# Moving the layer-norm square of a feed-forward stage from GpSimd to VectorE

## The chip, the cores and the metric

The kernel runs on the eight cores of one Trainium2 chip, two batch elements to a core, with no exchange between cores. The metric is the device time in microseconds (us) of the slowest core. The engines are named as in the profile: PE (TensorE matmul), PEld (its weight loads), DVE (VectorE), ACT (ScalarE), POOL (GpSimd) and SP (SyncE, which only issues DMAs here).

## The reference

A macaron layer on x of shape 16 x 2048 x 1024: a feed-forward block at half weight, attention with 16 heads, and the same feed-forward block again. The feed-forward block is followed by a five-step spiking neuron.

```python
def _layernorm(x, axis=-1, eps=1e-5):
    m = jnp.mean(x, axis=axis, keepdims=True)
    v = jnp.var(x, axis=axis, keepdims=True)
    return (x - m) / jnp.sqrt(v + eps)

def _L0_ffn_ref(x, W_fc, W_proj):
    h = jnp.square(jax.nn.relu(jnp.einsum('bsd,fd->bsf', x, W_fc)))
    y = jnp.einsum('bsf,df->bsd', h, W_proj)
    def step(mem, _):                        # BETA 0.9, THRESHOLD 1, 5 steps
        reset = spike_fn(mem - THRESHOLD)
        mem_new = BETA * mem + y - reset * THRESHOLD
        return (mem_new, spike_fn(mem_new - THRESHOLD))
    _, spks = jax.lax.scan(step, jnp.zeros_like(y), None, length=NUM_STEPS)
    return jnp.sum(spks, axis=0) / NUM_STEPS

x = x + 0.5 * _L0_ffn_ref(_layernorm(x), W_fc, W_proj)
x = x + _L0_attn_ref(_layernorm(x), W_q, b_q, W_k, b_k, W_v, b_v, W_o, b_o)
x = x + 0.5 * _L0_ffn_ref(_layernorm(x), W_fc, W_proj)
```

## The kernel before

Activations lie transposed: features on partitions, positions along the free dimension. Three stages follow each other, with a barrier over all engines between them: `emit_ffn` with tag `f1`, `emit_attn`, and `emit_ffn` with tag `f3`. By the order in which the program is written, each engine gets a list of its own instructions, in-order; an instruction waits on semaphores for the other engines' results that it reads and for the readers of what it overwrites.

A feed-forward stage works through 16 tiles of 256 positions (`nt`: two batch elements of eight tiles). The whole tile of x is one 128 x 2048 fp32 buffer, `f1x` (three of them in turn; 8 feature blocks of 256 columns). Both weight matrices stay in SBUF in bf16. A tile takes eight rounds (r = 0 to 7): round r has 32 matmuls of the first layer (`h_mms(r)`) woven with 32 of the second for the round before (`y_mms(r-1)`), and then `relu_round(r)`, on ACT, clears the two PSUM banks that the first layer wrote.

Two other strands are woven into the rounds of tile i:

- **The spikes of tile i-1** (`spike_thunks`, 23 thunks, lines 670 to 715): `f1m` gets its first value, and then four times DVE updates the membrane (lines 684 and 689, 128 x 2048 fp32), ACT takes the sign into `f1xbf` (line 693), and DVE adds the sign to the count, for which the buffer `f1xsq` is lent (line 696). At the end DVE forms the output in `f1m` from the count (line 700), adds it to x (line 704), and SP stores x and loads a tile three further on. The thunks are dealt out after rounds 1 to 4; after round 4 those that are left all go out.
- **The layer norm of tile i+1** (`emit_ln_parts`): `stages[0]` in round 1 is eight matmuls that sum x (`a1_mms`); `stages[1]` after round 4 is the square of x into `f1xsq` (`a2_pre`); `stages[2]` in round 5 is eight matmuls that sum the square (`a2_mms`), woven into the first half of the round, the first behind four matmuls; `stages[3]` (`b_pre`) is a row of small DVE and ACT operations (lines 370 to 392); `stages[4]` to `stages[6]` spread mean and scale and write `f1lnx` (lines 405 to 416).

So `f1xsq` holds the spike count of tile i-1 until line 700 has read it, and the square of tile i+1 afterwards. In the first tile of a stage no spikes are pending, and its own layer norm was done ahead of the loop, with the square on ACT (line 354). The last tile has no next tile, so a stage has 15 squares on line 359. The layer norm of the attention stage takes its square on ACT too.

Of the kernel before, what the change touches and what calls it, by code (L numbers as in the profile page):

```python
# [239 lines left out]
def build_nc(S=S_FULL, detect_races=False, debug_outputs=False):  # L240
# [41 lines left out]
    kb = KB()  # L282
# [11 lines left out]
    with top:  # L294
# [45 lines left out]
        def emit_ln_parts(xt_t, xn, lnx_t, lnxn, xsq_t, xsqn,  # L340
# [11 lines left out]
            def a2_pre(eng="scalar"):  # L352
              if eng == "scalar":
                  kb.op("scalar", lambda e, a=xsq_t, b_=xt_t: e.activation(
                    a[:, 0:2048], b_[:, 0:2048], AF.Square),
                      reads=(xB,), writes=(xsqB,))
              else:
                  kb.op("gpsimd", lambda e, a=xsq_t, b_=xt_t:
                        e.tensor_tensor(  # L359
                    a[:, 0:2048], b_[:, 0:2048], b_[:, 0:2048], OP.mult),  # L360
                      reads=(xB,), writes=(xsqB,))
# [48 lines left out]
            def stage_c(d0=0, d1=8):  # L410
              for dk in range(d0, d1):
# [5 lines left out]
                      lnx_t[:, sl], tmp_t[:, sl], ab_t[:, 256:512],  # L417
                      OP.subtract), reads=(tmpB, abB), writes=(lnxB,))
            return a1_mms, a2_pre, a2_mms, b_pre, b_mms, \
                b_post, stage_c  # L420

        def emit_ffn(src_dram, dst_dram, first, tag):
# [8 lines left out]
            if first:  # L431
              with ExitStack() as st2:
# [3 lines left out]
                for dk in range(8):  # L436
# [6 lines left out]
                    eng = "vector" if dk % 2 == 0 else "scalar"  # L443
# [9 lines left out]
                for g in range(8):  # L453
# [7 lines left out]
                    eng = "vector" if g % 2 == 0 else "scalar"  # L461
# [62 lines left out]
            def ln_stages(i):  # L524
                par = i % 3
                lp = i % 2
                return emit_ln_parts(
                    x_in[par], f"{tag}x{par}",
                    lnx[:, lp * 2048:(lp + 1) * 2048], tag + f"lnx{lp}",
                    xsq, tag + "xsq", ab, tag + "ab",  # L530
                    rows, tag + "rw", mb, tag + "m")
# [9 lines left out]
            for i in range(nt):  # L541
# [7 lines left out]
                def h_mms(r):  # L549
                    out = []  # L550
                    lp = i % 2
                    lnxv = lnx[:, lp * 2048:(lp + 1) * 2048]
                    lnxB_i = B(tag + f"lnx{lp}")
                    for pair in range(2):
                        for dk in range(8):
                            for fr in (2 * pair, 2 * pair + 1):
                                fk = r * 4 + fr
                                pt, pc = PB[pair], (fr % 2) * 256
                                out.append((pt[:, pc:pc + 256],
                                            wfc[:, dk * F4 + fk * 128:  # L560
                                                dk * F4 + (fk + 1) * 128],
                                            lnxv[:, dk * 256:
                                                 (dk + 1) * 256],
                                            256, B(f"pb{pair}"),
                                            dk == 0 and fr % 2 == 0,
                                            dk == 7 and fr % 2 == 1,
                                            (B(tag + f"wfg{r}"), lnxB_i)))
                    return out

                def y_mms(r):  # L570
                    out = []
                    slot = r % 2
                    for fr in range(4):
                        fk = r * 4 + fr
                        for dk in range(8):
                            pt = PB[2 + dk // 2]
                            pc = (dk % 2) * 256
                            out.append((pt[:, pc:pc + 256],
                                        wpr[:, fk * D + dk * 128:
                                            fk * D + (dk + 1) * 128],  # L580
                                        h_sb[:, slot * 1024 + fr * 256:
                                             slot * 1024 + (fr + 1) * 256],
                                        256, B(f"pb{2 + dk // 2}"),
                                        r == 0 and fr == 0 and dk % 2 == 0,
                                        r == 7 and fr == 3 and dk % 2 == 1,
                                        (B(tag + f"wpr{r}"), hB[fr // 2])))
                    return out

                def emit_mms(a, bl, extra=(), pre=4, front=False):
                    merged = []  # L590
                    ia = ib = 0
                    for j in range(min(pre, len(a))):
                        merged.append(a[ia]); ia += 1
                    while ia < len(a) or ib < len(bl):
                        if ib < len(bl):
                            merged.append(bl[ib]); ib += 1
                        if ia < len(a):
                            merged.append(a[ia]); ia += 1
                    if extra:
                        span = len(merged) // 2 if front else len(merged)  # L600
                        step = max(1, span // len(extra))
                        woven, ei = [], 0
                        for j, m in enumerate(merged):
                            woven.append(m)
                            if ei < len(extra) and j % step == step - 1:
                                woven.append(extra[ei]); ei += 1
                        woven.extend(extra[ei:])
                        merged = woven
                    kb_mms(merged)

                def relu_round(r):
                    slot = r % 2
                    for pair in range(2):
                        dst = h_sb[:, slot * 1024 + pair * 512:
                                   slot * 1024 + (pair + 1) * 512]
                        kb.op("scalar", lambda e, a=dst, pair=pair:
                              e.activation(  # L617
                            a, PW[0][:, pair * 512:(pair + 1) * 512],
                            AF.Relu),
                            reads=(B(f"pb{pair}"),), writes=(hB[pair],))  # L620
                        kb.op("scalar", lambda e, a=dst: e.activation(
                            a, a, AF.Square),
                            reads=(hB[pair],), writes=(hB[pair],))

                stages = ln_stages(i + 1) if i + 1 < nt else None
                emit_mms(h_mms(0), [])
                relu_round(0)
                for r in range(1, 8):
                    extra = ()
                    if stages is not None:  # L630
                        if r == 1:
                            extra = stages[0]()
                        elif r == 5:
                            extra = stages[2]()
                        elif r == 6:
                            extra = stages[4]()
                    emit_mms(h_mms(r), y_mms(r - 1), extra,
                             front=(r in (5, 6)))
                    relu_round(r)
                    if pending_spike[0] and r <= 4:  # L640
                        k_n = max(1, -(-len(pending_spike[0]) // (5 - r)))
                        for t_ in pending_spike[0][:k_n]:
                            t_()
                        del pending_spike[0][:k_n]
                        if not pending_spike[0]:
                            pending_spike[0] = None
                    if stages is not None:
                        if r == 4:
                            stages[1]("gpsimd")
                        elif r == 5:  # L650
                            stages[3]()
                        elif r == 6:
                            stages[5]()
                            stages[6]()
# [77 lines left out]
        def emit_attn():  # L732
# [487 lines left out]
            for n in ("aq", "ak", "av", "ax0", "ax1", "alnx", "axbf",  # L1220
                      "axsq", "aab", "arw", "atmp", "abvb", "astg",
                      "astg0", "astg1"):
                del bufs[n]

        emit_ffn(d_xt, d_x1t, first=True, tag="f1")
        emit_attn()
        emit_ffn(d_x2t, d_out, first=False, tag="f3")

        with ExitStack() as semstack:
# [54 lines left out]
```

How the kernel before makes its waits and increments, by code:

```python
            def body(eng):  # L220
                for o in kb.eng[engname].ops:
                    for sem, val in o.waits:
                        eng.wait_ge(sem.h, val)
                    inst = o.fn(eng)
                    for sem, val in o.incs:
                        inst.then_inc(sem.h, val - sem._last)
                        sem._last = val
                for q, pool in kb.dma_sems.items():
                    if q == engname:
                        for dsem in pool:
                            if dsem.n > 0:
                                eng.wait_ge(dsem.h, dsem.n)
```

## Time and profile before

| | us |
|---|---|
| two runs | 5948.51 and 6120.0 (median 6034.26) |
| the profiled execution | 5945.54 |
| its span, slowest core (core 4) | 5944.0 |
| spans of the eight cores | 5926.2 to 5944.0 |
| busy in the span: PE, DVE, ACT, POOL | 3831.4, 2003.7, 2095.0, 212.6 |

All rows are from core 4 of the profiled execution. Its feed-forward stages run from about 230 to 1710 us and from about 4470 to 5944 us; attention lies between. Busy time counts instructions, but not register, branch, semaphore and DMA-issuing ones. "Idle before" of an instruction is the time in which its engine had nothing running ahead of it, and behind the arrow stands what ended that. In the chain of waits, each step is followed back to what released it. The granted clock is TensorE's, as a share of 2.4 GHz: 1.00 is 2.4 GHz and 0.50 is 1.2 GHz, and a value between them is the mean of a stretch that has both.

### The profile page before, as it was taken

The numbers are of one execution on the slowest core, as the hardware profiler recorded it, in microseconds if no ns is written. First come the engines' busy times: TensorE is split into PE (matmuls) and PEld (weight loads), VectorE is DVE, ScalarE is ACT, GpSimd is POOL, SyncE is SP. The second block draws the span as 40 slices with busy tenths as digits, with TensorE's granted clock in tenths as the row PEclk, the third lists the DMA queues.
The fourth block names the chain that finished last, engine by engine and source line by source line (L and its number), as shares of the span: only waits on it lengthen the run. The fifth ranks groups of instructions, "written<-read, shape, count | busy, mean of one in ns | idle before, by whom it ended". The sixth has DMA issues, their size and how long they took to land.

```text
span 5944.0 us, 65612 instructions; the slowest of 8 cores (5926.2 to 5944.0 us)
## 1 busy us (share of the span) xinstructions
PE 3831.4 (64%) x24162; PEld 2272.0 (38%) x24194; DVE 2003.7 (34%) x3075; ACT 2095.0 (35%) x2497; POOL 212.6 (4%) x92
## 2 busy tenths in 40 slices
PE   0287877877826663666645663566647778778775
PEld 0165655655623330111113330111115556556554
DVE  0134434444441125322222115332212443443444
ACT  1133333333312211455732221455732333333333
POOL 0100000000000000000000000000000000000000
PEclk9998988988968875566867885667768889889887
DMA  4500000000030001010021001000031000000000
GB/s 170 191 15 29 15 29 29 15 29 29 8 113 22 22 1 43 29 29 8 21 99 36 17 5 43 29 29 1 29 98 51 29 29 15 29 23 22 29 15 22
DMA packets 140921, 222.37 MB, mean 37 GB/s; under 512 B 3376, under 2 KB 118064, under 8 KB 138560
## 3 DMA queue, kind: packets, MB, share of 16 engines
q1 hardware_dynamic: 116480, 117.45, 6.3%
q0 software_dynamic: 12864, 58.78, 2.9%
q10 hardware_dynamic: 11264, 41.95, 2.0%
q8 instruction: 200, 3.28, 0.2%
q14 instruction: 113, 0.93, 0.1%
HBM read 151.05 MB, written 67.11 MB: 37 GB/s over the span
## 4 chain that ended last, share of the span: by engine, by line
PE 44%; DVE 22%; ACT 15%; issue 8%; DMA 7%; POOL 3%; DVEq 1%; ACTq 0%; POOLq 0%; SPq 0%
PE pw L188 42%; ACT ae L1003 5%; DVE f3m L689 2%; DVE f1m L689 2%; DVE f3m L684 2%; DVE f1m L684 2%; ACT f1xbf L693 2%; ACT f3xbf L693 2%; PE pw L192 2%; DVE s_cden L892 1%; POOL f1xsq L359 1%; POOL f3xsq L359 1%; ACT ae L1013 1%; DVE awvu L1105 1%; DVE ae L1028 1%
## 5 line engine op out<-in xcount | busy, mean ns | idle before, releaser
L188 PE MATMUL pw<-f3lnx,f3wfc 128*128 128x256 bf16 x4096 | 887.3, 285 | 169.6 <-ACT f3h L617 154.9
L188 PE MATMUL pw<-f1lnx,f1wfc 128*128 128x256 bf16 x4096 | 886.1, 285 | 171.2 <-ACT f1h L617 156.1
L188 PE MATMUL pw<-f3h,f3wpr 128*128 128x256 bf16 x4096 | 868.8, 282 | 0.9
L188 PE MATMUL pw<-f1h,f1wpr 128*128 128x256 bf16 x4096 | 867.7, 282 | 0.8
L188 PE MATMUL pw<-ae,av 128*65 128x512 bf16 (+3 forms) x1664 | 460.3, 383 | 524.6 <-DVE ae L1028 208.5
L1003 ACT ACTIVATE ae<-pw,s_negc,c_f 128x1024 bf16<-128x1024 f32 x448 | 524.9, 1199 | 318.8 <-PE pw L192 237.8
L188 PEld LDWEIGHTS pw<-f1lnx,f1wfc 128*128 128x128 bf16 x4096 | 407.4, 101 | 253.2 <-issue 199.7
L188 PEld LDWEIGHTS pw<-f3lnx,f3wfc 128*128 128x128 bf16 x4096 | 408.0, 101 | 251.4 <-issue 197.3
L188 PEld LDWEIGHTS pw<-f3h,f3wpr 128*128 128x128 bf16 x4096 | 410.2, 100 | 135.8 <-issue 74.5
L188 PEld LDWEIGHTS pw<-f1h,f1wpr 128*128 128x128 bf16 x4096 | 409.9, 100 | 135.5 <-issue 74.4
L188 PEld LDWEIGHTS pw<-ae,av 128*65 128x65 bf16 x1664 | 153.3, 128 | 767.1 <-issue 754.5
L617 ACT ACTIVATE f3h<-pw 128x512 bf16<-128x512 f32 x256 | 151.5, 592 | 598.9 <-PE pw L188 598.9
L617 ACT ACTIVATE f1h<-pw 128x512 bf16<-128x512 f32 x256 | 151.5, 592 | 598.4 <-PE pw L188 598.3
L1028 DVE TENSOR_TENSOR ae<-ae,c_mask 128x128 bf16<-128x128 bf16 x512 | 114.1, 225 | 734.1 <-ACT ae L1003 573.8
L188 PE MATMUL pw<-alnx,awq 128*128 128x256 bf16 x1024 | 165.2, 328 | 172.1 <-DVE alnx L416 151.6
L192 PE MATMUL pw<-aq,ak 64*128 64x512 bf16 (+3 forms) x1280 | 274.0, 444 | 2.6 <-issue 2.6
L188 PE MATMUL pw<-f1x,c_onesc 128*1 128x256 f32 x256 | 77.6, 390 | 241.1 <-DMA f1x<-xt 241.0
L693 ACT ACTIVATE f1xbf<-f1m 128x2048 bf16<-128x2048 f32 x64 | 122.2, 1910 | 286.2 <-DVE f1m L689 286.2
L693 ACT ACTIVATE f3xbf<-f3m 128x2048 bf16<-128x2048 f32 x64 | 122.2, 1910 | 285.5 <-DVE f3m L689 285.5
L188 PEld LDWEIGHTS pw<-alnx,awq 128*128 128x128 bf16 x1024 | 117.5, 117 | 226.8 <-issue 195.5
L370 DVE TENSOR_SCALAR arw<-pw 1x256 f32<-1x256 f32 x16 | 6.6, 411 | 535.9 <-PE pw L188 535.9
L820 ACT ACTIVATE aq<-pw,c_bq 128x256 bf16<-128x256 f32 x128 | 60.7, 474 | 351.1 <-PE pw L188 342.2
(146 smaller groups left out, 4471.5 us busy)
## 6 DMA issues: line engine op xcount, KB each, us to landing
ax<-x1t SPq DMA_DIRECT2D x32, 1024.0 KB, 6.8
f1x<-xt SPq DMA_DIRECT2D x16, 1024.0 KB, 5.5
x1t<-f1x SPq DMA_DIRECT2D x16, 1024.0 KB, 4.4
x2t<-ax SPq DMA_DIRECT2D x16, 1024.0 KB, 6.8
f3x<-x2t SPq DMA_DIRECT2D x16, 1024.0 KB, 5.4
out<-f3x SPq DMA_DIRECT2D x16, 1024.0 KB, 4.4
f1wst<-wfc POOLq DMA_DIRECT2D x4, 2048.0 KB, 8.1
f1wst<-wfc ACTq DMA_DIRECT2D x4, 2048.0 KB, 7.8
```

The source lines that it names most:

```text
L188: sp=stop: eng.matmul(o, l, r, start=st, stop=sp))
L192: eng.matmul(o, l, r, start=st, stop=sp, tile_position=tp))
L359: e.tensor_tensor(a[:, 0:2048], b_[:, 0:2048], b_[:, 0:2048], OP.mult),
L617: e.activation(a, PW[0][:, pair * 512:(pair + 1) * 512], AF.Relu),
L684: xbf=xbf: e.scalar_tensor_tensor(mb[:], mb[:], 0.9, xbf[:], OP.mult, OP.subtract),
L689: yb=yb: e.tensor_tensor(mb[:], mb[:], yb[:], OP.add),
L693: mb=mb: e.activation(xbf[:], mb[:], AF.Sign),
L820: w=dst, bs=bias, st=st: e.activation(w[:, hc * S + st * 256: hc * S + (st + 1) * 256], PB[hj][:, 0:256], AF.Identity, bias=bs[:, hc:hc + 1]),
L892: e.tensor_reduce(s_cden[0:1, 4 + pp:5 + pp], PB[pbk][0:1, 0:512], AX, OP.max),
L1003: ep=ept, b=b: e.activation(ep[:, 0:1024], PW[par2][:, 0:1024], AF.Exp, bias=s_negc[:, b:b + 1], scale=c_f32[:, 0:1]),
L1013: ep=ept, b=b: e.activation(ep.rearrange("p (c n) -> p c n", c=2)[:, :, u0:512], PW[par2].rearrange("p (c n) -> p c n", c=2)[:, :, u0:512] ...
L1028: ep=ept: e.tensor_tensor(ep[:, off:off + 128], ep[:, off:off + 128], c_mask[:], OP.mult),
```

## The change

The square of stages[1] is issued on the vector engine, after round 4 as before, and `a2_pre` issues its tensor_tensor on the engine that it is handed. Operands, shape and types stay (128 x 2048, fp32 read twice, bf16 written).

```diff
@@ -355,7 +355,7 @@
               else:
-                  kb.op("gpsimd", lambda e, a=xsq_t, b_=xt_t:
+                  kb.op(eng, lambda e, a=xsq_t, b_=xt_t:
                         e.tensor_tensor(
                     a[:, 0:2048], b_[:, 0:2048], b_[:, 0:2048], OP.mult),
                       reads=(xB,), writes=(xsqB,))
@@ -646,7 +646,7 @@
                     if stages is not None:
                         if r == 4:
-                            stages[1]("gpsimd")
+                            stages[1]("vector")
                         elif r == 5:
                             stages[3]()
```

## Rows read from the trace of the kernel before

**Rows 1.** The page, parts 1 and 4: engines, then the last chain
```profile
PE 3831.4 (64%) x24162; PEld 2272.0 (38%) x24194; DVE 2003.7 (34%) x3075; ACT 2095.0 (35%) x2497; POOL 212.6 (4%) x92
...
PE 44%; DVE 22%; ACT 15%; issue 8%; DMA 7%; POOL 3%; DVEq 1%; ACTq 0%; POOLq 0%; SPq 0%
```

**Rows 2.** PE's waits, whole span: who for, us in total, times, longest us
```profile
PE pw L188 <- ACT f1h L617: 156.1, 28, 8.1
...
PE pw L188 <- POOL f3xsq L359: 106.2, 14, 14.7
...
PE pw L188 <- POOL f1xsq L359: 106.1, 14, 14.6
```

**Rows 3.** Line 359: duration ns min/median/max, first and last start us
```profile
L359 POOL TENSOR_TENSOR f1xsq<-f1x x15: 3593/5708/5710, 248.7 to 1564.4; 128x2048 bf16<-128x2048 f32 x15
```

**Rows 4.** The chain over one tile's square: start us, us, what
```profile
569.37 5.72 POOL f1xsq L359
...
575.09 0.14 issue
...
575.22 11.64 PE pw L188 x68
```

**Rows 5.** DVE in order of time, same tile: start us, us, what [idle before]
```profile
568.00 1.23 DVE L700 TENSOR_SCALAR f1m<-f1xsq 128x2048 f32<-128x2048 bf16 x1
...
569.33 2.29 DVE L704 TENSOR_TENSOR f1x<-f1x,f1m 128x2048 f32<-128x2048 f32 x1
...
571.54 0.41 DVE L370 TENSOR_SCALAR f1rw<-pw 1x256 f32<-1x256 f32 x1
...
583.43 0.41 DVE L373 TENSOR_SCALAR f1rw<-pw 1x256 f32<-1x256 f32 x1 [11.49 <-PE pw L188]
```

**Rows 6.** POOL in order of time: second and last square of each feed-forward stage
```profile
389.12 5.71 POOL L359 TENSOR_TENSOR f1xsq<-f1x 128x2048 bf16<-128x2048 f32 x1 [136.86 <-DVE f1m L700]
...
1564.40 5.71 POOL L359 TENSOR_TENSOR f1xsq<-f1x 128x2048 bf16<-128x2048 f32 x1 [85.14 <-DVE f1m L700]
...
4617.92 5.71 POOL L359 TENSOR_TENSOR f3xsq<-f3x 128x2048 bf16<-128x2048 f32 x1 [136.26 <-DVE f3m L700]
...
5793.68 5.71 POOL L359 TENSOR_TENSOR f3xsq<-f3x 128x2048 bf16<-128x2048 f32 x1 [85.07 <-DVE f3m L700]
```

**Rows 7.** DVE groups by line: busy us, mean ns | idle before
```profile
L689 DVE TENSOR_TENSOR f1m<-f1m,f1y 128x2048 f32<-128x2048 f32 x64 | 146.7, 2292 | 6.7
...
L416 DVE TENSOR_TENSOR f1lnx<-f1m,f1ab 128x256 bf16<-128x256 f32 x128 | 54.4, 425 | 14.1 <-DVE f1m L413 1.0
...
L413 DVE TENSOR_TENSOR f1m<-f1x,f1ab 128x256 f32<-128x256 f32 x128 | 54.4, 425 | 13.7 <-DVE f1lnx L416 0.5
...
L673 DVE TENSOR_SCALAR f1m<-f1y 128x2048 f32<-128x2048 f32 x16 | 19.6, 1227 | 122.5 <-ACT f1y L662 122.5
...
L875 DVE TENSOR_TENSOR axbf<-aq 128x512 bf16<-128x512 bf16 x64 | 26.2, 412 | 74.7 <-ACT av L845 74.5 <-issue 0.2
```

**Rows 8.** Four stretches: busy us of each engine, then granted clock, DMA share, GB/s
```profile
486.00:490.00 4.00, 4.00 (x20) 1.66 (x18) 0.00 (x0) 0.00 (x0) 0.00 (x0) 0.60 0.62 179
...
578.00:582.00 4.00, 4.00 (x19) 1.81 (x19) 0.00 (x0) 0.00 (x0) 0.00 (x0) 0.58 0.71 238
...
667.00:671.00 4.00, 4.00 (x20) 1.63 (x19) 0.00 (x0) 0.00 (x0) 0.00 (x0) 0.61 0.69 210
...
759.00:763.00 4.00, 4.00 (x20) 1.84 (x19) 0.00 (x0) 0.00 (x0) 0.00 (x0) 0.59 0.71 233
```

**Rows 9.** PE in order of time: its restart in the tiles before and after
```profile
485.43 0.37 PE L188 MATMUL pw<-f1xsq,c_ones 128*1 128x256 bf16 x1 [7.02 <-POOL f1xsq L359]
...
666.00 0.37 PE L188 MATMUL pw<-f1xsq,c_ones 128*1 128x256 bf16 x1 [7.01 <-POOL f1xsq L359]
```

**Rows 10.** Line 376 on DVE: ns min/median/max; its first instance in time
```profile
L376 DVE TENSOR_TENSOR f1rw<-f1rw x16: 412/414/3327, 249.2 to 1578.2; 1x256 f32<-1x256 f32 x16
...
249.20 3.33 DVE L376 TENSOR_TENSOR f1rw<-f1rw 1x256 f32<-1x256 f32 x1
```

## Prediction

> **What bounds the kernel now.** The page comes first: PE is busy 64% of the span and holds 44% of the chain that ended last, with DVE (22%) and ACT (15%) behind it; POOL is busy 4% and still holds 3% of that chain [rows 1]. So PE is the engine that everything turns around, but stretches in which it waits for a string of vector work set the end too. The list of PE's waits says which: in the two feed-forward stages it waits 28 times for line 359 on POOL, 106.1 + 106.2 us in all, and before that 28 times for ACT, because relu_round(4) sits behind the last sign of the spikes [rows 2]. A stage has 15 squares [rows 3], so 14 of them, all but the first, stop PE.
>
> The chain through one tile shows how. The square starts at 569.37, is done at 575.09, and 0.13 us later PE goes on [rows 4]; the chain comes to it from line 700 on DVE, which is what released POOL [rows 5, 6]. The reader is to see that PE has nothing else to do there: the first square-summing matmul is the fifth instruction of round 5 and PE works in order. Ahead of it PE had been idle for ACT as well, so nothing earlier hides the square. What a tile costs follows from the starts of the squares: from the second to the last of a stage there are 13 intervals, (1564.40 - 389.12) / 13 = 90.41 us in the first stage and (5793.68 - 4617.92) / 13 = 90.44 in the second [rows 6].
>
> **The change, part by part.** Removed: 30 POOL instructions. 28 of them lie on the path with 5.71 us each [rows 3, 6]. Added: 30 DVE instructions of the same shape. No instruction of before has exactly this form (fp32 read twice, bf16 written, one tensor as both inputs). The nearest is line 689, two fp32 inputs of 128x2048: 2.29 us. Writing bf16 instead of fp32 changes nothing at 256 columns (lines 416 and 413, both 425 ns), and reading one tensor as both inputs brings nothing odd (line 875: 412 ns for 512 bf16 columns) [rows 7]. I take 2.29 us. From below the bound is line 673 with one fp32 input, 1.23 us [rows 7]; from above the fastest POOL square, 3.59 us [rows 3].
>
> Place on DVE: the thunks that are left after round 4 are put out ahead of stages[1], so the square stands behind line 704, the addition to x. That one starts at 569.33 and takes 2.29 us, and the next DVE instruction started at 571.54 [rows 5]; the square takes that place. It runs 571.54 to 573.83, PE goes on 0.13 us later at 573.96 instead of 575.22 [rows 4]: 1.26 us sooner, and I take 1.2, since the added wait for the tile's load costs a moment though the load has long landed (PE summed the same x in round 1). So of the 5.71 - 2.29 = 3.42 us that the instruction gets shorter, two thirds go into waiting for line 704, beside which POOL used to run. Queued behind the square on DVE are line 370, ready at 571.54, and line 373, which today sits idle 11.49 us until 583.43 for PE's sums [rows 5]: moved by 2.29 us, line 370 is still done long before anyone asks. The store of x waits for line 704 only, which stays ahead of the square, so SP's queue does not move; POOL's own queue has nothing behind a square until the barrier.
>
> What the clock makes of it. In the four stretches of 4 us around successive restarts the mean grant lies between its two levels, 0.50 (1.2 GHz) and 1.00 (2.4 GHz) [rows 8]; a stretch of 4 us with mean m changes level 8 x (1 - m) us after its start: at 489.2, 581.4, 670.1 and 762.3. PE had been idle for most of the time ahead of each restart. The restarts are at 485.43, 575.22 and 666.00 [rows 4, 9], so the low level outlasts them by 3.8, 6.1 and 4.1 us in turn. The returns lie 92.2, 88.8 and 92.2 us apart: the long and the short tile alternate, and the mean, 90.5, is the mean spacing of above. From a return to the next restart it takes 86.0 us after a short low stretch (489.2 to 575.22) and 84.6 after a long one (581.4 to 666.00), as less work is left then. With the change, 86.0 becomes 84.8 after a short one too. That is the case which is followed by 4.1 us and a spacing of 88.8 today; then every tile is of the short kind, and the spacing is 88.8 instead of 90.4 to 90.5, 1.65 us less instead of 1.2. This is the value I take; the bounds are 0.6 (the return stays where it was, so the 1.2 us are won at half rate) and 1.65.
>
> A rule of the Trainium skill speaks against this extra: the page TensorE: Matmul & The Clock Gate (Part 1: The HAM clock gate) says that the number of matmuls run cold at a start varies between runs with the phase, and advises against fitting to one count. By it the clock term averages out, which makes the sum the one of the second case below. The trace disagrees in so far as its low stretches come in a regular order.
>
> The first square of a stage is another matter. It starts at 248.7, off PE's path, and is the short one, 3.59 us [rows 3]; but line 376 on DVE starts at 249.20 and takes 3.33 us, where its median is 0.41 [rows 10]. It ends at 252.53, right after the square (248.7 + 3.6 = 252.3). A row operation on DVE is thus held up 2.9 us by POOL's square, and it stands in the layer norm of the first tile, for which PE is waiting with nothing to do. With the change the square stands behind that layer norm in DVE's order, and 2.9 us go in each stage; it then runs beside the rounds of the first tile, DVE being idle there (no spikes are pending).
>
> Sum per stage: 13 x 1.65 = 21.5, 1.2 behind the last square, 2.9 at the start: 25.6. Two stages: 51. Attention has no such square. From the profiled execution's 5945.54 that gives 5894; the lower of the two runs shown, 5948.51, is 3 us from it, and the median, 6034.26, is the mean of that and a far longer one, so the forecast goes by the profiled execution.
>
> **The rivals.**
> 1. *As above*, 5894: chance 0.57.
> 2. *The clock term averages out*: 2 x (14 x 1.2 + 2.9) = 39, 5906. For it: the low stretch ranged from 3.8 to 6.1 us, and eight cores need not keep step. Chance 0.20.
> 3. *The returns stay where they are*: 2 x (14 x 0.6 + 2.9) = 23, 5923. Against it: the two spacings in the rows, 88.8 and 92.2, leave no room for a mean that does not follow the chain. 0.09.
> 4. *More than that*: if the square could start where line 700 ends, the whole 3.42 us would be won, 2 x (14 x 3.42 + 2.9) = 102, 5844; line 704 stands ahead of it in the list. If it takes 1.23 us as line 673 does, 1.06 more a tile, 28 x (1.2 + 1.06) + 5.8 = 69, 5877; two inputs against one speak against it. Together 0.06.
> 5. *The change does nothing on the path*: a square of 3.5 us on DVE gives back all (571.54 + 3.54 = 575.08, where POOL's ends), and only the start is won: 5940. This is near POOL's own 3.59. 0.04.
> 6. *Slower*: the same place, DVE's square between line 704 and PE's restart, past 3.54 + 0.2 us (the start's 5.8 us over 28 tiles). Line 376 shows that a DVE instruction can be stretched many times when another engine stands in its way [rows 10], and the store and the next load run just then. At twice line 689, 4.58 us, it is 28 x 1.04 - 5.8 = 23 more, 5969. Against it: POOL, which was in the way there, has nothing left to run. 0.04.
>
> **How the numbers follow.** The likeliest case gives 5894. Cases 1 to 3 hold 0.86; a range from 5877 (the double-rate bound) to 5921 takes in the first two whole with the few us by which executions differ, and part of the third, about 8 in 10. About 2% is what a measurement of this kernel can tell from no change, that is 119 us: no case reaches it downward (5844 at most is 1.7%), and upward the square would have to take near 8 us. Faster by over 2%: 0.02; within: 0.96; slower: 0.02.
>
> **What would show it.** In the changed kernel's profile: no line 359 on POOL; a DVE group of 15 squares a stage at 2.29 us; line 704 unchanged at 2.29 and the square starting right at its end; PE's 28 waits for the square about 5.8 us instead of 7.0; line 376 with a maximum near 0.41; squares 88.8 us apart without the alternation. A square longer than 2.3 us, an alternation that goes on, or line 376 still long would each show which step failed. A longer wait of PE for ACT in round 5 would mean that the relu, not the square, had become the last.

## The result and the profile after

The changed kernel takes 5902.12 us (median of its runs). In some executions of each of these kernels the cores of a die run at a lower granted clock and the time is longer; the ratios, the rows and, where nothing else is said, the times and spans below leave those executions or dies out, and without them the changed kernel lies at 5895 to 5903 us. The ratio to the kernel before was 0.9892 (95% interval 0.9865 to 0.992) in the first comparison and 0.991 (0.9889 to 0.9931) in a second one: faster by about 1%, inside the 2% band. Execution by execution, the profiled one takes 5895.25 us against 5945.54, which is 50.3 less.

The page of the changed kernel (core 0), parts 1 and 4 as in [rows 1]:

```profile
PE 3828.0 (65%) x24194; PEld 2266.5 (38%) x24194; DVE 2064.5 (35%) x3105; ACT 2095.6 (36%) x2497; POOL 45.2 (1%) x62
...
PE 44%; DVE 23%; ACT 15%; issue 9%; DMA 7%; DVEq 1%; ACTq 0%; POOL 0%; POOLq 0%; SPq 0%
```

Thirty instructions have gone from POOL to DVE (92 to 62, 3075 to 3105). POOL has left the chain, and DVE holds only one point more of it.

The waits of PE on core 0 (us in total, times, longest), to be read against [rows 2]:

```profile
PE pw L188 <- ACT f1h L617: 157.4, 28, 8.0
PE pw L188 <- DVE f1xsq L359: 89.3, 14, 14.0
PE pw L188 <- DVE f3xsq L359: 89.0, 14, 14.0
```

The same 14 stops a stage are left, each 1.2 us shorter (106.1 to 89.3 us over 14), and the wait for ACT ahead of them is as it was. The change shortens the stop and does not remove it.

DVE and then PE in order of time over one tile's square on core 0 (start us, us, then what), as in [rows 4, 5]; below them the DVE group of the square and line 376's minimum, median and maximum in the first stage:

```profile
566.86 2.29 DVE L704 TENSOR_TENSOR f1x<-f1x,f1m 128x2048 f32<-128x2048 f32 x1
569.07 2.29 DVE L359 TENSOR_TENSOR f1xsq<-f1x 128x2048 bf16<-128x2048 f32 x1
571.27 0.41 DVE L370 TENSOR_SCALAR f1rw<-pw 1x256 f32<-1x256 f32 x1
579.01 0.41 DVE L373 TENSOR_SCALAR f1rw<-pw 1x256 f32<-1x256 f32 x1 [7.34 <-PE pw L188]
```

```profile
571.50 0.37 PE L188 MATMUL pw<-f1xsq,c_ones 128*1 128x256 bf16 x1 [5.77 <-DVE f1xsq L359]
```

```profile
L359 DVE TENSOR_TENSOR f1xsq<-f1x 128x2048 bf16<-128x2048 f32 x15 | 34.3, 2284 | 0.0
...
L376 DVE TENSOR_TENSOR f1rw<-f1rw x16: 412/414/415, 251.6 to 1555.7; 1x256 f32<-1x256 f32 x16
```

The square takes line 370's old place, right behind line 704, and lasts 2.28 us. From the start of line 704 to PE's restart it is 571.50 - 566.86 = 4.64 us; before it was 575.22 - 569.33 = 5.89 [rows 4, 5]. Line 376 no longer has an instance of 3.3 us.

Last, the squares of the second and the last tile of each stage, and four stretches of 4 us around successive returns of the clock (the third value from the end is the mean grant), to be read against [rows 6, 8]. A return is the moment at which the grant goes from 0.50 back to 1.00 behind PE's restart; the time from the restart to it is called the low stretch:

```profile
391.49 2.28 DVE L359 TENSOR_TENSOR f1xsq<-f1x 128x2048 bf16<-128x2048 f32 x1
1545.26 2.29 DVE L359 TENSOR_TENSOR f1xsq<-f1x 128x2048 bf16<-128x2048 f32 x1
4594.39 2.29 DVE L359 TENSOR_TENSOR f3xsq<-f3x 128x2048 bf16<-128x2048 f32 x1
5747.08 2.28 DVE L359 TENSOR_TENSOR f3xsq<-f3x 128x2048 bf16<-128x2048 f32 x1
```

```profile
485.00:489.00 4.00, 4.00 (x22) 1.78 (x20) 0.00 (x0) 0.00 (x0) 0.00 (x0) 0.71 0.73 220
574.00:578.00 4.00, 4.00 (x22) 1.84 (x21) 0.00 (x0) 0.00 (x0) 0.00 (x0) 0.75 0.77 236
662.00:666.00 4.00, 4.00 (x20) 1.75 (x18) 0.00 (x0) 0.00 (x0) 0.00 (x0) 0.65 0.54 163
751.00:755.00 4.00, 4.00 (x21) 1.76 (x20) 0.00 (x0) 0.00 (x0) 0.00 (x0) 0.68 0.56 153
```

The spacing of the squares is (1545.26 - 391.49) / 13 = 88.75 us in the first stage and (5747.08 - 4594.39) / 13 = 88.67 in the second. The returns, at 487.3, 576.0, 664.8 and 753.6, are 88.7 to 88.8 us apart: there is no long tile any more.

The time can also be split by stage, as the mean over the eight cores. From its first sum of x to its last instruction, the first feed-forward stage went from 1466.4 to 1439.6 us and the second from 1501.8 to 1474.8, 27 less in each. The time between them, with attention, whose code did not change, went from 2718.9 to 2724.5; among the cores of the kernel before it ranges from 2710 to 2728.

### The profile page after: what moved, and what is told of

Same layout as the page of the kernel before. It is cut to its first block, busy times and chain, and to the rows that moved or that the text cites. A ratio compares the mean times of both kernels' runs of the same rounds, so it can differ in the third digit from the quotient of the medians.

```text
span 5893.7 us, 65525 instructions; the slowest of 8 cores (5877.0 to 5893.7 us)
## 1 busy us (share of the span) xinstructions
PE 3828.0 (65%) x24194; PEld 2266.5 (38%) x24194; DVE 2064.5 (35%) x3105; ACT 2095.6 (36%) x2497; POOL 45.2 (1%) x62
## 4 chain that ended last, share of the span: by engine, by line
PE 44%; DVE 23%; ACT 15%; issue 9%; DMA 7%; DVEq 1%; ACTq 0%; POOL 0%; POOLq 0%; SPq 0%
PE pw L188 42%; ACT ae L1003 5%; DVE f1m L689 2%; DVE f3m L689 2%; DVE f1m L684 2%; DVE f3m L684 2%; ACT f3xbf L693 2%; ACT f1xbf L693 2%; PE pw L192 2%; DVE s_cden L892 1%; ACT ae L1013 1%; DVE awvu L1105 1%; DVE ae L1028 1%; DMA f1wst<-wfc 1%; ACT aq L820 1%
```

## The experiments

Most shorten or lengthen one piece of the chain. Where a diff has no other note, it is against the changed kernel.

**The first square by itself, and the other 28 by themselves.**

```diff
-                            stages[1]("vector")
+                            stages[1]("vector" if i == 0 else "gpsimd")     # e1
+                            stages[1]("gpsimd" if i == 0 else "vector")     # e2
```

> Only the first square of each feed-forward stage is on DVE, the other 28 stay on POOL. Theory (POOL's square holds up line 376): line 376 at 0.41 us at most in both stages, PE's first round 2.9 us sooner after the sums in each stage, the other squares 90.4 us apart as before; span some 6 us under the kernel before, 5938. Rival (line 376 is long for a reason of its own, such as being early in a stage): line 376 still 3.3 us and no gain.

> The other way round: the first square of each stage on POOL, 28 on DVE. Theory: line 376 at 3.3 us again in its first instance, squares 88.7 us apart as in the changed kernel, span about 5.8 us above the changed kernel's, 5899. Rival (the parts are not independent): another spacing than 88.7.

Measured with the first square alone on DVE: 5939.02 us in the profiled execution against 5945.54, with the other squares 90.5 us apart in both stages (core 4). With the other 28 alone: squares 88.76 and 88.69 us apart, spans of 5892 to 5904 us on die 1, whose cores in the changed kernel had 5877 to 5893. A total of a single execution is weak evidence for so small a part, so the first stage's start is read by itself: from its first sum of x to its first matmul on `f1lnx` it takes 25.5 us before and 25.6 with the other 28, but 22.2 in the changed kernel and with the first square alone (means over the cores). Line 376 in the first stage, first for e1 on core 4 and then for e2 on core 5:

```profile
L376 DVE TENSOR_TENSOR f1rw<-f1rw x16: 412/413/415, 246.7 to 1574.6; 1x256 f32<-1x256 f32 x16
```

```profile
L376 DVE TENSOR_TENSOR f1rw<-f1rw x16: 412/414/3326, 253.1 to 1560.7; 1x256 f32<-1x256 f32 x16
```

The long instance goes and comes with the engine of the first square, and with nothing else. So a POOL square does hold up a row operation on DVE, and the parts of the change add up: some 6 us for two squares off the path, and the rest for the 28 on it.

**A delay ahead of the square.** One or two operations on a row of 256 elements (a single partition), whose results nobody uses, are put on DVE between line 704 and the square.

```diff
                         if r == 4:
+                            for _d in range(1):          # e3; range(2) in e4
+                                kb.op("vector", lambda e: e.tensor_tensor(
+                                    rows[0:1, 512:768], rows[0:1, 0:256],
+                                    rows[0:1, 0:256], OP.mult),
+                                    reads=(B(tag + "rw"),),
+                                    writes=(B(tag + "rw"),))
                             stages[1]("vector")
```

> The changed kernel with one row operation of 0.41 us (0.5 with its gap) on DVE ahead of each square, its result unused. Theory A (the returns of the clock keep a spacing of 88.75 us as long as the restart leaves a low stretch that is no shorter than the shortest seen, 3.3 to 3.5 us): the low stretch after a restart shrinks from 4.6 to about 3.6 us, the squares stay 88.7 apart, span as the changed kernel's within 3 us. Rival B (the clock averages out, each us of the restart costs one): squares 89.2 apart, 28 x 0.5 = 14 us more, 5908.

> Two such operations, 1.04 us with their gaps. Theory A: the low stretch can't shrink by 2 us from 4.6, so that returns of 92.2 us come in between those of 88.75; squares 89.9 apart on average, 1.2 x 26 + 2 = 33 us more than the changed kernel, 5926. Rival B: 1.04 us a tile, 89.7 apart, 5922. Together with the single delay: by A the first costs nothing and the second all of it, by B each costs the same.

DVE in order of time, with one delay (core 5) and with two (core 1):

```profile
570.01 2.29 DVE L710 TENSOR_TENSOR f1x<-f1x,f1m 128x2048 f32<-128x2048 f32 x1
572.22 0.41 DVE L650 TENSOR_TENSOR f1rw<-f1rw 1x256 f32<-1x256 f32 x1
572.56 2.27 DVE L359 TENSOR_TENSOR f1xsq<-f1x 128x2048 bf16<-128x2048 f32 x1
```

```profile
565.87 2.29 DVE L710 TENSOR_TENSOR f1x<-f1x,f1m 128x2048 f32<-128x2048 f32 x1
568.08 0.92 DVE L650 TENSOR_TENSOR f1rw<-f1rw 1x256 f32<-1x256 f32 x2
568.93 2.27 DVE L359 TENSOR_TENSOR f1xsq<-f1x 128x2048 bf16<-128x2048 f32 x1
```

From the addition's start to the square's start it is 2.55 and 3.06 us, where the changed kernel has 2.21: the delays are 0.34 and 0.85, less than expected, because the square overlaps the row operation's end. The squares of the second and the last tile of the first stage, one delay and then two:

```profile
394.87 2.27 DVE L359 TENSOR_TENSOR f1xsq<-f1x 128x2048 bf16<-128x2048 f32 x1
1548.98 2.27 DVE L359 TENSOR_TENSOR f1xsq<-f1x 128x2048 bf16<-128x2048 f32 x1
```

```profile
388.98 2.27 DVE L359 TENSOR_TENSOR f1xsq<-f1x 128x2048 bf16<-128x2048 f32 x1
1555.34 2.27 DVE L359 TENSOR_TENSOR f1xsq<-f1x 128x2048 bf16<-128x2048 f32 x1
```

One delay leaves the spacing at 88.78 us (88.75 in the changed kernel), and the spans of die 1, 5879 to 5894, are those of the changed kernel too. Its low stretch behind the restart settles at 3.6 us, where the changed kernel's settles at 4.5: the delay was taken out of the time at 1.2 GHz. The rows are PE's restart in the eleventh of the fourteen tiles and the mean grant behind it, first of the changed kernel (core 0, return at 1286.04), then with one delay (core 5, return at 1288.72):

```profile
1281.55 0.37 PE L188 MATMUL pw<-f1xsq,c_ones 128*1 128x256 bf16 x1 [5.76 <-DVE f1xsq L359]
1283.00:1287.00 4.00, 4.00 (x20) 1.79 (x19) 0.00 (x0) 0.00 (x0) 0.00 (x0) 0.62 0.55 145
```

```profile
1285.13 0.37 PE L188 MATMUL pw<-f1xsq,c_ones 128*1 128x256 bf16 x1 [6.09 <-DVE f1xsq L359]
1286.00:1290.00 4.00, 4.00 (x21) 1.66 (x19) 0.00 (x0) 0.00 (x0) 0.00 (x0) 0.66 0.55 154
```

In the second stage of that core a low stretch of 6.5 us at the start had to shrink first; the mean spacing of the squares there is 88.97, and the returns are 88.7 to 88.8 us apart all the same. Two delays give 89.72 us, and 89.60 in the second stage: a return of 92.2 us comes in at every third or fourth tile, the others stay at 88.7 to 88.8. Three returns in turn with two delays (core 1), at 844.7, 933.5 and 1025.6:

```profile
842.00:846.00 4.00, 4.00 (x21) 1.81 (x20) 0.00 (x0) 0.00 (x0) 0.00 (x0) 0.66 0.74 229
931.00:935.00 4.00, 4.00 (x22) 1.80 (x20) 0.00 (x0) 0.00 (x0) 0.00 (x0) 0.69 0.59 184
1023.00:1027.00 4.00, 4.00 (x21) 1.74 (x20) 0.00 (x0) 0.00 (x0) 0.00 (x0) 0.67 0.56 196
```

The spans of die 0 are 5910 to 5924 us, 22 to 31 more than the changed kernel's on that die (5886 to 5894). The whole of the rounds says the same with less scatter: from a stage's first matmul on the normalized x to its last instruction, one delay costs 1.5 us in the first stage and 2.9 in the second, and two cost 13.7 and 12.7 (means over the cores of the die, against the same cores of the changed kernel), where a straight count gives 14 x 0.34 = 4.8 and 14 x 0.85 = 11.9. So the first 0.34 us cost less than half of themselves and the other 0.51 about 0.8. This is theory A, though the first delay is not quite free; by B it would have made the spacing 89.1 in the first stage, where it is 88.78.

**The square ahead of the addition.** The square goes into the list of thunks between lines 700 and 704. The loop's handling of the new entry is left out of the diff; in a stage's first tile the square stays behind round 4.

```diff
+                    th.append("SQ")          # issues stages[1]("vector")
                     th.append(lambda: kb.op("vector", lambda e, xt=xt,
                         mb=mb: e.tensor_tensor(
                         xt[:], xt[:], mb[:], OP.add),
```

> The changed kernel with the square issued ahead of line 704 instead of behind it, so that it starts where line 700 ends, 2.2 us sooner. Theory A: the returns of the clock come 88.75 and 85.3 us apart in turn (3.4 less, the step by which 92.2 and 88.75 differ), squares 87.0 apart on average, 1.7 x 26 + 4 = 48 us under the changed kernel: 5846. Rival B (clock averages out): squares 86.5 apart, 28 x 2.2 = 62 us less: 5832. Rival C (PE is held by relu_round(4) on ACT anyway): no gain.

Measured: 5861.51 and 5862.51 us, beside 5945 to 5951 before on the same chip. PE's stop for the square falls to 3.56 us, in the row of its restart on core 4:

```profile
559.79 0.37 PE L188 MATMUL pw<-f1xsq,c_ones 128*1 128x256 bf16 x1 [3.56 <-DVE f1xsq L359]
```

The squares are 86.79 and 86.69 us apart, between the 87.0 of A and the 86.5 of B, so this one does not tell the two apart. Up to the last square, the returns do come 85.3 and 88.7 to 88.8 us apart and never between, but not strictly in turn: 85.3 is the more frequent. The total fell short of both theories by 15 to 30 us. Part of it is in the waits of PE from the last square of the second stage to the end, for the changed kernel first (both core 4):

```profile
PE pw L188 <- DVE f3xsq L359: 14.0, 1, 14.0
PE pw L188 <- ACT f3h L617: 4.3, 1, 4.3
```

```profile
PE pw L188 <- ACT f3h L617: 12.5, 2, 8.2
PE pw L188 <- DVE f3xsq L359: 3.6, 1, 3.6
```

The entry for line 359 is the stop that the last square itself ends, so it lies ahead of the stretch compared. Behind it, both kernels wait 4.3 us once for ACT, and the edited one waits 8.2 us once more, in the last tile. There a tile's list of spikes has no load at its end, and is dealt out 6, 6, 5, 5 over the four rounds; with the added entry it is 6, 6, 6, 5, and one more sign gets ahead of relu_round(4), which PE then waits for. From the last square's start to the end it takes 155.8 us instead of 146.6: the edit loses some 9 us in each stage by its own dealing, not by the square's place.

**A buffer of its own for the square.** `f1sqo`, 128x2048 bf16, takes the square, which then waits for x and no longer for the spike count. In e6 it stays on POOL; in e7 it is on DVE, issued ahead of the spikes of round 1; in e8 the spikes are dealt over five rounds besides.

```diff
+            sqo = mksbuf(ph, tag + "sqo", [128, 2048], BF16)
...
-                    xsq, tag + "xsq", ab, tag + "ab",
+                    sqo, tag + "sqo", ab, tag + "ab",
...
+                    if stages is not None and r == 1:     # e7, e8: here
+                        stages[1]("vector")               # and not at r == 4
-                    if pending_spike[0] and r <= 4:
-                        k_n = max(1, -(-len(pending_spike[0]) // (5 - r)))
+                    if pending_spike[0] and r <= 5:       # e8 alone
+                        k_n = max(1, -(-len(pending_spike[0]) // (6 - r)))
```

> The square gets a buffer of its own, so it needn't wait for the spike count, and stays on POOL as in the kernel before. Theory (what PE waits for is the square's place behind the spikes, not the engine): no wait of PE for the square any more; PE restarts in round 5 when relu_round(4) is done, about 8 us sooner than before; 28 x 8 = 224 us off the kernel before, 5720, less what POOL's square holds up on DVE by 2 to 3 us when it falls beside an operation with two SBUF inputs. Rival (something else of the spikes keeps PE): gain under 60 us.

> The square with a buffer of its own, on DVE, issued ahead of the spikes of round 1, where DVE sat idle 15.5 us for the first sign. Theory: free on DVE, and PE no longer waits for it; 8.0 us a tile under the kernel before less 0.6 to 1.7 of what the move alone had won: about 5720 by 28 x 8 + 6 from before. The list of PE's waits keeps line 617 (ACT) with 7 to 8 us a tile. Rival: the square in front of line 673 delays the spikes by 2.3 us, which comes back in PE's wait for ACT: 5780.

> As the one before, with the 23 spike thunks dealt over five rounds instead of four. Theory: fewer signs sit ahead of relu_round(4), so PE's wait for ACT in round 5 falls below 8 us; 3 to 6 us a tile more than the kernel with the own buffer alone: 5560 to 5640. Rival: the spike chain (36 us of DVE and ACT in turn) is the bound wherever it is cut, and the wait moves to round 6: within 30 us of the kernel with the own buffer alone.

On POOL (e6) the cores of one die had spans of 5693 to 5712 us in the profiled execution; over three executions, one die of each, they lie at 5693 to 5722 with a mean of 5706. On DVE (e7) it is 5704 to 5712 us where 5720 was expected, a ratio of 0.9596 (0.9579 to 0.9614), and the mean span of a core is 5698; in the kernel before it is 5939 on the same chip. So the buffer is worth 233 us with the square still on POOL, and the engine and the earlier place together 8 more. PE's list for the stages in e7 (core 5) has no line 359 left:

```profile
PE pw L188 <- ACT f3h L618: 162.7, 30, 8.3
PE pw L188 <- ACT f1h L618: 162.3, 29, 8.4
```

POOL's square and DVE still meet in e6. The first row is of POOL's squares, the second of the layer-norm multiplication on DVE (core 1, first stage):

```profile
L359 POOL TENSOR_TENSOR f1sqo<-f1x x15: 3593/3600/3802, 252.6 to 1398.7; 128x2048 bf16<-128x2048 f32 x15
```

```profile
L413 DVE TENSOR_TENSOR f1m<-f1x,f1ab x128: 424/425/1642, 262.2 to 1489.9; 128x256 f32<-128x256 f32 x128
```

The square takes its 3.59 us in nearly all cases, since no line 704 runs beside it. A few multiplications of 0.43 us are stretched to up to 1.6, and line 376 takes 3.33 us again, twice in each stage. Whether that is all of the 8 us was not tested.

With five rounds (e8) it is 5630.6 to 5640.3 us, a ratio of 0.9471 (0.9454 to 0.9488), and thus beats both kernels by over 250 us. That is at the upper end of the range expected by the theory that the signs ahead of relu_round(4) were the next wait; its rival, within 30 us of e7, falls: the two kernels are at least 63 us apart.

**Both again.**

> The changed kernel itself, timed beside the kernel before on one chip. By the profiles it is 50 us under the kernel before, a ratio of 0.9915; by the first comparison of the two, 0.9892, it is 64. The five rounds tell which of the two is its size: I expect 0.990 to 0.993, with spans of 5870 to 5900 on cores that are not disturbed.

> The kernel with the own buffer and the spikes dealt over five rounds once more, for a profile of it: about 5630 us, PE's wait for ACT in round 5 gone, 15 rather than 28 waits for line 618 a stage, and row operations of the layer norm (line 392) that PE has to wait for.

The changed kernel came out at 0.991 (0.9889 to 0.9931), which is 53 us off 5945.54, with six of its eight executions at 5898 to 5902 us; the kernel before has three at 5946 to 5950 on that chip. The kernel of e8 took 5782.9 us this time, at a mean granted clock of 0.76 to 0.78, so only its list of PE's waits is read. On core 4, second stage and then first, it has line 618 16 and 15 times, 70.7 and 57.4 us, the longest 5.3 (30 and 29 times and up to 8.4 in e7), and line 392 with 53.3 and 30.3 us (26.2 and 25.2 in e7). The wait for ACT has halved as expected; DVE's row operations have come up in the second stage, and hardly in the first.

## Why the prediction was right or wrong

The mechanism held: the square's length and place, the spacing of the tiles and the long line 376 came out as forecast. The step that failed is the last one of the sum, which took the 51 us off one execution, 5945.54, and gave the 6120.0 us beside it no term but "far longer". The forecast of 5894 us thus stands 140 us, 2.3%, under the median of 6034.26 that it had before it, while its own sum is 51 us, 0.9%; its chance of 0.96 for a change within 2% fits the sum and not that distance.

What the runs showed in its place: like executions differ by about 50 us, and the medians by an amount that depends on which executions they hold. The profiled pair is 50.3 apart. The medians of the first comparison, 6020.67 and 5902.12, are 119 apart. Its ratio of 0.9892, which is 64 us, has two runs at 5985 on the side of the kernel before; the three at 5948 to 5951 (mean 5949.2) and the changed kernel's seven at 5895 to 5903 (mean 5899.3) are 50 apart. On one chip, 5946 to 5950 and 5898 to 5902 are 48 apart, and the second ratio says 53.

That the profiled execution came within 1 us of the forecast is in part luck. Each feed-forward stage won 27 us where the sum has 25.6, and the time between them, which the change does not touch, happened to be 5.6 us longer.

- **The square on DVE.** Taken as 2.29 us from line 689; measured 2.28. Neither the double rate of line 673 nor POOL's 3.59 came into it.
- **Its place behind line 704.** Taken as PE's restart 1.2 us sooner; measured 5.89 - 4.64 = 1.25, and 1.2 a stop in PE's list.
- **Line 370 and line 373 behind it.** Line 370 moved by the square's length, and line 373 still sat idle 7.34 us for PE: nothing came back there.
- **The clock term.** Taken as a spacing of 88.8 us in place of 90.4; measured 88.75 and 88.67. It was the least certain term, and the delay kernels show the reason by more than the number: in the first stage, 0.34 us more at the same place costs 0.03 us a tile and 0.85 costs 0.97. Rival 2, each us for one us, falls by that pair, and rival 3, returns that stay where they are, by the returns' spacing. The page TensorE: Matmul & The Clock Gate of the Trainium skill (Part 1: The HAM clock gate) says that the number of cold matmuls at a start varies with the phase; the trace agrees in so far as in the kernel before the low level outlasted the restart by 3.8, 6.1 and 4.1 us in three tiles in turn. Its advice, to fit to no count, did not hold in this loop, where two spacings took turns before, and 88.7 to 88.8 us alone held through both stages of the changed kernel.
- **The first square.** Taken as 2.9 us a stage from line 376. From line 376's start to PE's first matmul on `f1lnx` it was 17.97 us before and is 14.28 on the same core (core 4), 3.7 less: the 2.9, and the rest because the two matmuls that spread the rows ran quicker too. In the second stage it is 17.83 and 14.54, 3.3 less, so the term was a little small. The cause was inferred from two instances; e1 and e2 show it. The page SBUF — State Buffer of the Trainium skill (Who interferes with whom) states it: a DVE instruction with two SBUF inputs contends with a GpSimd instruction that reads SBUF, and the port pair that they share is an exclusive lock. This trace agrees in both directions: line 376 at 3.33 us beside a square, and a square at 5.71 us beside line 704, alone 3.59.
- **Rivals 4 to 6.** None of their conditions came about. Rival 4's first half, the square where line 700 ends, is e5: the start was 2.2 us sooner, and the spacing fell by 1.97. An estimate from these numbers, 26 x 1.97 for the intervals and 2 x 2.2 for the last squares, less the dealing's 18, is 37 us, which is the gain that was measured beyond the changed kernel.

The forecast did not ask for the price of the stop itself. The move left the square waiting for a lent buffer; with a buffer of its own (e7) the gain over the kernel before is 240 us, nearly five times that of the move, and all but 8 of it comes with the square still on POOL (e6).

## What to carry to other kernels

When an engine is late, ask first what its instruction waits for: here the buffer that it shared with another strand held PE up for 7 us a tile, and the engine was worth 1.2 of them. An instruction on a rarely used engine is not free for its neighbours: look for single long instances (the maximum beside the median) of short operations near it. Where a loop stops TensorE once in each turn, read the spacing of the turns and of the clock's returns together: in this loop small shifts at one place cost next to nothing or more than their own size.

## What was not expected of the hardware

With one stop a tile, the returns of the clock keep to few spacings: 88.7 to 88.8 and 92.1 to 92.2 us in the kernel before, 88.7 to 88.8 alone in the changed one, these two again with two delays, and 85.3 with 88.7 to 88.8 in e5. The length of a tile followed those and not the work alone, so that 0.34 us of added work all but vanished and a further 0.51 us cost about 0.8. What sets the spacings is not shown here.
